# Row scores of two head pairs at once: four 64x64 tiles of TensorE in place of one full-width product

### What is the reference?

```python
qh, kh, vh = split(q), split(k), split(v)          # 16 heads of 8 channels
scores = jnp.einsum('bhqd,bhkd->bhqk', qh * scale, kh)
scores = jnp.where(mask[:, None] == 0, jnp.float32(-1000000000.0), scores)   # first layer only
probs = jax.nn.softmax(scores, axis=-1)
out = jnp.einsum('bhqk,bhkd->bhqd', probs, vh)
return out.transpose(0, 2, 1, 3).reshape(B, S, H * DH) @ ow.T + ob
```

### Which lines change?

A step of `row_scores` now takes two pairs and both heads in four products. Each has a contraction over one head's 64 partitions and 64 rows of output: head h reads the partitions from 64h on and writes bank h, pair 2u + a writes the partitions from 64a on. Twelve steps a batch take the place of 24 products. `row_scores` is called at the start and the end of an even t and in the middle of an odd one. A step writes both banks and waits until both have been read. VectorE reads them in two instructions in the masked layer and in one (128 x 2 x 500) in the other. The maxima are laid out anew, and `turn_maxima` follows; its number of products stays the same.

```diff
             def turn_maxima(b, g):
 ...
                 for tt in range(HALF):
-                    for r in (0, QW):
-                        mm = pe.matmul(bank[r:r + 2, tt * T:(tt + 1) * T], mpart[:, g * HALF + tt, :], res["identb"][:, r:r + T], start=True, stop=True)
+                    r = tt % 2 * QW
+                    for h in range(2):
+                        mm = pe.matmul(bank[h * QW:h * QW + 2, tt * T:(tt + 1) * T], mpart[:, g * HALF + tt // 2 * 2 + h, :], res["identb"][:, r:r + T], start=True, stop=True)
                 mm.then_inc(mT_done, 1)
 
-            def row_scores(i, s, t, k, first):
-                b = 2 * i + s
-                m = THIRDS * b + SB * t + k
 ...
-                if not (first and t == 0 and k < 2):
-                    pe.wait_ge(s_taken, m - 1)
-                pe.matmul(row_ps[:, (SB * t + k) % 2, 0:SW], qpack[:, s, t, :, :].rearrange("x h q -> x (h q)"),
-                          kpack[:, s, t, k * SW:(k + 1) * SW], start=True, stop=True).then_inc(s_done, 1)
+            def row_scores(i, s, u, k, first):
+                m = STEPS * (2 * i + s) + SB * u + k
 ...
+                if not (first and u == 0 and k == 0):
+                    pe.wait_ge(s_taken, TAKES * m)
+                for a in range(2):
+                    for h in range(2):
+                        r = slice(h * QW, h * QW + QW)
+                        mm = pe.matmul(row_ps[a * QW:a * QW + QW, h, 0:SW], qpack[r, s, 2 * u + a, h, :], kpack[r, s, 2 * u + a, k * SW:(k + 1) * SW], start=True, stop=True)
+                mm.then_inc(s_done, 1)
 ...
                 for t in range(PAIRS):
-                    row_scores(i, s, t, 0, first)
+                    if t % 2 == 0:
+                        row_scores(i, s, t // 2, 0, first)
 ...
-                    row_scores(i, s, t, 1, first)
+                    if t % 2:
+                        row_scores(i, s, t // 2, 2, first)
 ...
-                    row_scores(i, s, t, 2, first)
+                    if t % 2 == 0:
+                        row_scores(i, s, t // 2, 1, first)
 ...
-            def take_scores(b, s, t, k):
 ...
+            def take_scores(b, s, u, k):
+                dve.wait_ge(s_done, STEPS * b + SB * u + k + 1)
                 if masked:
 ...
+                    for h in range(2):
+                        dve.memset(carrier[:, h:h + 1], 0.0)
+                        dve.tensor_tensor_reduce(scratch[:, h, :], row_ps[:, h, 0:SW], maskb[:, s, k * SW:(k + 1) * SW].bitcast(F32), 1.0, -3.0e38, ALU.add, ALU.max, mxp[:, u, h, k:k + 1]).then_inc(s_taken, 1)
                 else:
-                    dve.tensor_reduce(mxp[:, t, k:k + 1], bank, AX.X, ALU.max).then_inc(s_taken, 1)
+                    dve.tensor_reduce(mxp[:, u, :, k], row_ps[:, :, 0:SW], AX.X, ALU.max).then_inc(s_taken, 1)
 ...
                 for t in range(PAIRS):
-                    for k in range(SB):
-                        take_scores(b, s, t, k)
 ...
+                    if t % 2 == 0:
+                        take_scores(b, s, t // 2, 0)
+                    if t % HALF == 0 and not (first and t == 0):
+                        split_maxima(b - 1 if t == 0 else b, 1 if t == 0 else 0)
+                    if t < SB and not last:
+                        rest_of_keys(b + 1, 1 - s, t)
+                    if t == 6 and not first:
+                        normalise(b - 1)
+                    if t == 7 and not first:
+                        join_heads(b - 1)
+                    take_scores(b, s, t // 2, 1 + t % 2)
```

More of the change, by code:

```diff
@@ L264, in xattn_phase @@
     HALF = PAIRS // 2
-    THIRDS = PAIRS * SB
+    STEPS = HALF * SB
+    TAKES = 2 if masked else 1
     with ExitStack() as ctx:
@@ L280, in xattn_phase @@
         ones = sb("ones", [C, PAIRS * KEYS // 8], BF16)
-        mxp = sb("mxp", [C, PAIRS, SB])
+        mxp = sb("mxp", [C, HALF, 2, SB])
         nmax = sb("nmax", [C, HALF])
@@ L434, in batch @@
                     load_maskT(b + 2)
-                    sp.wait_ge(s_taken, THIRDS * (b + 1))
+                    sp.wait_ge(s_taken, TAKES * STEPS * (b + 1))
                     load_mask(b + 2, s)
@@ L534, in turn_maxima @@
                 for tt in range(HALF):
-                    for r in (0, QW):
-                        mm = pe.matmul(bank[r:r + 2, tt * T:(tt + 1) * T], mpart[:, g * HALF + tt, :], res["identb"][:, r:r + T], start=True, stop=True)
+                    r = tt % 2 * QW
+                    for h in range(2):
+                        mm = pe.matmul(bank[h * QW:h * QW + 2, tt * T:(tt + 1) * T], mpart[:, g * HALF + tt // 2 * 2 + h, :], res["identb"][:, r:r + T], start=True, stop=True)
                 mm.then_inc(mT_done, 1)
-            def row_scores(i, s, t, k, first):
-                b = 2 * i + s
-                m = THIRDS * b + SB * t + k
[L542 to L545, removed]
-                if not (first and t == 0 and k < 2):
-                    pe.wait_ge(s_taken, m - 1)
-                pe.matmul(row_ps[:, (SB * t + k) % 2, 0:SW], qpack[:, s, t, :, :].rearrange("x h q -> x (h q)"),
-                          kpack[:, s, t, k * SW:(k + 1) * SW], start=True, stop=True).then_inc(s_done, 1)
+            def row_scores(i, s, u, k, first):
+                m = STEPS * (2 * i + s) + SB * u + k
+                if u == 0 and k == 0:
+                    pe.wait_ge(qpack_ready, 2 * (2 * i + s) + 2)
+                if u % 2 == 0 and k == 0:
+                    pe.wait_ge(kpack_dma[s][u // 2], 16 * SLOTS * (i + 1))
+                if not (first and u == 0 and k == 0):
[5 more added lines that the diff above has]
+                mm.then_inc(s_done, 1)
             def key_scores(b, s, t, banks, first):
@@ L815, in _ @@
         def _(dve):
-            def take_scores(b, s, t, k):
[L817 to L820, removed]
+            def take_scores(b, s, u, k):
+                dve.wait_ge(s_done, STEPS * b + SB * u + k + 1)
                 if masked:
-                    if t == 0 and k == 0:
+                    if u == 0 and k == 0:
                         dve.wait_ge(mask_ready, b + 1)
-                    dve.memset(carrier[:, turn:turn + 1], 0.0)
-                    dve.tensor_tensor_reduce(scratch[:, turn, :], bank, maskb[:, s, k * SW:(k + 1) * SW].bitcast(F32), 1.0, -3.0e38, ALU.add, ALU.max, mxp[:, t, k:k + 1]).then_inc(s_taken, 1)
+                    for h in range(2):
+                        dve.memset(carrier[:, h:h + 1], 0.0)
+                        dve.tensor_tensor_reduce(scratch[:, h, :], row_ps[:, h, 0:SW], maskb[:, s, k * SW:(k + 1) * SW].bitcast(F32), 1.0, -3.0e38, ALU.add, ALU.max, mxp[:, u, h, k:k + 1]).then_inc(s_taken, 1)
                 else:
-                    dve.tensor_reduce(mxp[:, t, k:k + 1], bank, AX.X, ALU.max).then_inc(s_taken, 1)
+                    dve.tensor_reduce(mxp[:, u, :, k], row_ps[:, :, 0:SW], AX.X, ALU.max).then_inc(s_taken, 1)
             def split_maxima(b, g):
                 cols = slice(g * HALF, (g + 1) * HALF)
+                found = mxp[:, 2 * g:2 * g + 2, :, :].rearrange("c u h k -> c (u h) k")
                 n = 2 * b + g + 1
-                dve.wait_ge(s_taken, THIRDS * b + SB * HALF * (g + 1))
+                dve.wait_ge(s_taken, TAKES * (STEPS * b + SB * 2 * (g + 1)))
                 if masked:
-                    dve.tensor_reduce(nmax0[:, :], mxp[:, cols, :], AX.X, ALU.max, negate=True).then_inc(nmax0_ready, 1)
+                    dve.tensor_reduce(nmax0[:, :], found, AX.X, ALU.max, negate=True).then_inc(nmax0_ready, 1)
                     dve.wait_ge(nmax0_ready, n)
@@ L839, in split_maxima @@
                 else:
-                    dve.tensor_reduce(nmax[:, :], mxp[:, cols, :], AX.X, ALU.max, negate=True).then_inc(nmax_step, 1)
+                    dve.tensor_reduce(nmax[:, :], found, AX.X, ALU.max, negate=True).then_inc(nmax_step, 1)
                 dve.wait_ge(nmax_step, n)
```

### Where does the old version spend its time?

One profiled execution on the slowest core, in us unless ns is written; L12 is line 12 of the kernel. 1 busy time (PEld: TensorE's weight loads), 2 busy tenths in 40 slices (PEclk: granted clock), 3 DMA queues, 4 the chain that ended last, 5 costly groups with the idle time before them and its releaser, 6 DMA issues. The chain is left out here.

```text
span 2392.6 us, 77346 instructions
## 1 busy us (share of the span) xinstructions
PE 2226.8 (93%) x30996; PEld 1563.2 (65%) x30996; DVE 1527.2 (64%) x4479; ACT 1362.7 (57%) x2346; POOL 820.6 (34%) x686
## 2 busy tenths in 40 slices
PE   4899999999999999899868799999999999997998
PEld 2577777777767777678744476776777777664554
DVE  3677677676767767467634677777777777763222
ACT  2566666666666666512321476777777677763443
POOL 4555555555555555035400422322222223210000
PEclk8999999999999999989968899999999999998999
DMA  5666555555555655100000555465464554521000
GB/s 147 153 147 142 139 139 139 139 139 139 145 139 146 143 149 145 37 1 0 0 17 31 117 139 122 105 142 119 112 145 109 124 138 105 131 66 71 1 0 15
DMA packets 86930, 247.46 MB, mean 103 GB/s; under 512 B 17488, under 2 KB 19344, under 8 KB 86288
## 3 DMA queue, kind: packets, MB, share of 16 engines
q1 hardware_dynamic: 78032, 197.35, 34.4%
q10 hardware_dynamic: 8640, 46.08, 7.0%
HBM read 91.92 MB, written 0.92 MB: 39 GB/s over the span
## 5 line engine op out<-in xcount | busy, mean ns | idle before, releaser
L826 DVE CUSTOM_DVE_ANT_0 p_scratch<-p_row_ps,p_maskb 128x500 f32<-128x500 f32 x768 | 502.9, 673 | 257.1 <-issue 246.0
L828 DVE TENSOR_REDUCE p_mxp<-p_row_ps 128x1 f32<-128x500 f32 x768 | 496.5, 673 | 185.3 <-PE p_row_ps L548 183.7
L548 PE MATMUL p_row_ps<-p_kpack,p_qpack 128*128 128x500 bf16 x1536 | 547.9, 381 | 38.2 <-DVE p_mxp L828 14.0
L571 PEld LDWEIGHTS p_sT_ps<-p_qpack,p_kpack 128*128 128x128 bf16 (+1 forms) x6144 | 441.0, 100 | 217.2 <-issue 57.3
L571 PE MATMUL p_sT_ps<-p_qpack,p_kpack 128*128 128x112 bf16 (+1 forms) x6144 | 549.0, 213 | 7.9 <-issue 2.6
L712 ACT ACTIVATE p_pT<-p_sT_ps 128x896 f32<-128x896 f32 x512 | 469.5, 917 | 63.6 <-PE p_sT_ps L571 56.0
L457 POOL TENSOR_TENSOR p_kpart<-p_krest,p_zero 128x500 bf16<-128x500 f32 x192 | 196.7, 1024 | 640.1 <-DVE p_krest L851 639.8
L587 PE MATMUL p_pv_ps<-p_pT,p_vx 128*32 128x112 f32 (+1 forms) x12288 | 405.9, 263 | 8.5 <-issue 7.5
L587 PEld LDWEIGHTS p_pv_ps<-p_pT,p_vx 128*32 128x32 f32 (+1 forms) x12288 | 285.9, 109 | 52.2 <-issue 9.8
L567 PE MATMUL p_sT_ps<-p_pen,identb 128*128 128x448 bf16 (+2 forms) x1024 | 284.3, 306 | 3.2 <-ACT p_qpack L744 1.9
L714 ACT ACTIVATE p_pT<-p_sT_ps 128x448 f32<-128x448 f32 x512 | 279.2, 545 | 0.9 <-PE p_sT_ps L571 0.9
(11 more groups left out here) (208 smaller groups left out, 2484.1 us busy)
## 6 DMA issues: line engine op xcount, KB each, us to landing
p_kpack<-p_kpart SPq DMA_DIRECT2D x768, 187.5 KB, 6.4
x_ctxT<-in_ctxT ACTq DMA_DIRECT2D x60, 750.0 KB, 7.8
p_maskb<-in_mask SPq DMA_DIRECT2D x64, 328.1 KB
p_maskT<-in_maskT SPq DMA_DIRECT2D x32, 336.0 KB, 7.0
e_w<-in_w SPq DMA_DIRECT2D x2, 2048.0 KB, 10.9
x_ctxT<-in_ctxT SPq DMA_DIRECT2D x2, 1500.0 KB, 6.2
p_kpack<-p_ones SPq DMA_DIRECT2D x8, 375.0 KB, 5.9
p_qsel<-in_qsel SPq DMA_DIRECT2D x1, 1536.0 KB, 6.9
```

The source lines that it names most:

```text
L548: pe.matmul(row_ps[:, (SB * t + k) % 2, 0:SW], qpack[:, s, t, :, :].rearrange("x h q -> x (h q)"), kpack[:, s, t, k * SW:(k + 1) * SW], st ...
L571: mm = pe.matmul(sT_ps[0:m, k, c:c + ROWS].rearrange("x (h q) -> x h q", q=T), kpack[:, s, t, j * KC:j * KC + m], qpack[:, s, t, :, 0:T], ...
L826: dve.tensor_tensor_reduce(scratch[:, turn, :], bank, maskb[:, s, k * SW:(k + 1) * SW].bitcast(F32), 1.0, -3.0e38, ALU.add, ALU.max, mxp[: ...
L828: dve.tensor_reduce(mxp[:, t, k:k + 1], bank, AX.X, ALU.max).then_inc(s_taken, 1)
```

### How long did it take before?

| what | value |
|---|---|
| median of the timed runs | 2383.79 us |
| the profiled execution, its own time | 2394.35 us |
| its span | 2392.6 us |
| TensorE matmul busy | 2226.8 us (93%) |
| VectorE busy | 1527.2 us (64%) |
| ScalarE busy | 1362.7 us (57%) |
| row products (line 548) | 1536, busy 547.9 us |
| masked layer, 200 to 600 us | TensorE busy 397.05 of 400 us, granted clock 1.00 |
| masked layer, same stretch | 329 row products, 24 to a batch |
| unmasked layer, 1400 to 1800 us | TensorE busy 386.22 of 400 us, granted clock 1.00 |
| unmasked layer, same stretch | 378 row products, 24 to a batch |

### Did it help?

The kernel now needs 4.0% more time.

The changed kernel takes 2482.55 us (median of four runs, 2477.14 to 2486.92) against 2385.93 us before: ratio 1.0403, 95% interval 1.037 to 1.0436. It is 97 us slower, 1.5 us in each of the 64 batches of the two cross-attentions. The forecast was 2420 us, range 2350 to 2475. The profiled execution spans 2476.7 us.

The account below looks back on a forecast made before the run. The prediction took TensorE to bound both cross-attention layers. Tile gain and cost cancel; bank waits of +0.5 us, with the rest some +0.6 us a batch, give 64 x 0.6 = 38 us more: 2420 us, range 2350 to 2475.

Parts of the forecast that it names:

- the streaming: Row products: 12 steps a batch replace 24 products, at 0.22 us each if four tiles truly stream at once.
- gain and cost of the tiles cancel: Row products, per batch: 2.6 us saved in streaming against 2 us of shape changes and 0.6 us of loads.
- 2.6 us a batch saved in streaming: Row products: 12 x 0.22 us saved, 170 us over 64 batches, if four tiles stream at once.
- 2 us of shape changes: TensorE, per batch: four full trips into tiles at 0.25 us and eight about half trips at 0.12 us.
- 0.6 us of weight loads: Four loads ahead of each row-product step, some 0.05 us each, 0.6 us a batch.
- The price of a visit to tiles between full-width products: TensorE's trip into tiles and back, read at line 587's weighing: 0.2 to 0.25 us beyond the streaming.
- the weighing's columns stream at the speed of the others: Line 587's 32-wide products: columns counted at the speed of the products before them, to get the trip's cost.
- four steps a batch between full-width products and eight beside a weighing: Places of the twelve steps: four cost a full trip of 0.25 us, eight about half, 0.12 us.
- the wait for the banks: Row-score banks: the next step waits until both are read, 1.5 to 3 us a batch against 1 to 2 before, so +0.5.
- the total of +0.6: Whole change: bank waits of +0.5 us with the rest, some +0.6 us a batch, 38 us over 64 batches.

### Why was the prediction right in its direction and wrong in its size?

**The main cause.** A step fills both PSUM banks of the row scores, and the next waits until VectorE has read both, so the double buffering is gone. The new order with plain full-width products, without a 64x64 tile, took 2497.8 us against 2395.1 (4.3% slower), as much as the whole change (4.0%). With each bank handed over by itself, the same order took 2424.3 us against 2394.3: about 71 of its 103 us came back. In the traces TensorE's idle time for these banks is 15.5 us before, 82.9 us after, 95.5 us in the order alone and 29.8 us with single handover. Of the change's own 97 us, about 54 went away when VectorE read 64 columns in place of 500, so that no bank was waited for.

**Right: the streaming.** The prediction took it that the four tiles stream together. They do: a step of four 500-column products gives way to the next product after 0.34 us, where four in turn would take 0.88.

**Nearly right, in part by luck: gain and cost of the tiles cancel.** It set 2.6 us a batch saved in streaming against 2 us of shape changes and 0.6 us of weight loads. With VectorE's reads shortened from 500 columns to 64, so that no bank is waited for, the same order took 2409.1 us with tiles and 2390.6 without: 18.5 us over 64 batches, 0.3 us each, so the balance was close. Its parts were not all right:

- The price of a visit to tiles between full-width products, put at 0.2 to 0.25 us, measured 0.25 in the timeline of a kernel that did each of its 24 row products a batch in 128x64 tiles, at the old places; that kernel was 223 us slower. The working said that the weighing's columns stream at the speed of the others; 0.24 comes out only if an f32 column takes twice as long, as the value projections do (1024 columns, 0.90 us to the next start in the trace of before). The Trainium skill, "TensorEngine Tiling (Array Packing)", Key Properties, says that a change of tiling mode drains TensorE. The traces agree: about 0.10 us without a start ahead of each visit.
- It counted four steps a batch between full-width products and eight beside a weighing. The timeline has six, and seven in the masked layer: the step at the start of t = 0 and the one at the start of t = 2 stand between projections, and in the masked layer the one at t = 4 stands between the sum of the penalties and a projection.
- A shape change also slows the f32 product behind it by 0.10 us, for which the sum had no term. The key and value projections' records are 45.5 us longer in the changed kernel (199.4 to 221.8 and 202.7 to 225.8 us).
- No row and no run shows the 0.6 us of weight loads. The runs give only the balance of gain and cost.

**Too small: the wait for the banks, the term that tips the sum.** It was put at 1.5 to 3 us a batch against 1 to 2 before, and taken as +0.5. These ranges differ by 0.5 to 1 us, so +0.5 was their low end; the total of +0.6 has 0.1 us more than its terms. Shortening VectorE's reads took 3.4% off the changed kernel (from 4.0% to 0.7% above the kernel before), 80 us or 1.25 us a batch, and 28 us off the kernel before (2395.1 to 2366.8), 0.44 us a batch. The difference is 0.8 us where +0.5 was taken. Both levels were overstated by about as much, near 1 us: the trace of before had 15.5 us of such waits in all, a row that the prediction did not use. That the two errors nearly cancel was luck.

**Missing: the order's price beside the waits.** With the shortened reads the new order still cost 24 us with full-width products (2390.6 against 2366.8 us), 0.4 us a batch, for which the sum had no term. By the traces 20.7 us of it are f32 projections that now stand directly behind a product of another shape, three a batch at 0.10 us; no run tested this by itself. So 0.8 us for the banks, 0.4 for the order and 0.3 for the tiles give 1.5 us a batch, 97 us, where 0.6 us and 38 us were forecast.

**What the forecast did not see about the parts.** The two do not add. The tiles cost 18.5 us where no bank is waited for and nothing where one is (4.0% slower than before with tiles, 4.3% without, intervals overlapping). The likely reason, argued and not tested, is that TensorE would stand idle then in any case. The Trainium skill, same page, PSUM Bottleneck, warns that the copy out of PSUM may become the limit once tiles speed TensorE up. Here VectorE was busy only 61% of the span; the limit was when it gave both banks back, and full-width products met it too.

### What carries over to other kernels?

When one step is made to fill every buffer that two used to share in turn, price it as lost double buffering: at each gap between two steps, the wait is what the whole read and its handover take beyond that gap. Take the waits of before from the trace. Try the new order with the old operation first; here that one run tells that the tiles are not the main cost. When products are moved, look at which ones now stand directly behind another shape. A single visit to tiles does not pay here: it cost 0.25 us between full-width products, more than the 0.22 us that a halved product saves. Whether many steps of one shape in a row would pay was not tried.

### What was not expected of the hardware?

- An f32 product that directly follows a product of another shape is slower, whether that was a 64x64 step, the 32-wide weighing or the 2-row product of the maxima. The two products of a key projection took 1.00 us from first start to last end behind full-width ones and 1.10 behind another shape; the eight of a value projection took 1.05 and 1.15 to 1.16 us. A bf16 product behind such a visit took 0.04 us longer (0.25 against 0.21).
- After one idle stretch of 2.88 us in the unmasked layer (no wait that the profile shows), the granted clock stayed at 1.00 at first and was then 0.50, that is 1.2 GHz, from 1517 to 1520 us. A key projection in that stretch took 2.04 us in place of 1.10. From 1521 us on the clock was 1.00 again. What stopped TensorE was not tried.
